# Convolution's result laid out by image, and max(x, 0) of the softplus moved from VectorE to ScalarE

## What was changed

The scratch tensor xc is stored as (image, channel, row, column). The convolution's store writes it from the same buffers, so that one partition's 3,584 bytes go to 16 places of 224 bytes. The loads of the dt phase and of combine read a channel of one image as one piece of 12,544 bytes, where they read 56 rows of 224 bytes. In the dt phase the softplus pass is split: ScalarE writes max(v, 0) from psT to the dt ring right after Abs, and VectorE adds ln to it in place. TensorE's refill of psT and the waits for room in the dt ring now hang on ScalarE's pass.

```diff
@@ conv_phase
-        orows = xc_dram.rearrange("c h b w -> (c h) b w")
+        orows = xc_dram.rearrange("b c h w -> (c h) b w")
@@ dt_phase, sync
-                sp.dma_start(x[s][:, 0], xc_dram[0:128, :, b, :]).then_inc(xl[s], 16)
+                sp.dma_start(x[s][:, 0], xc_dram[b, 0:128]).then_inc(xl[s], 16)
                 for k in range(2):
-                    sp.dma_start(x[s][64 * k:64 * k + 64, 1], xc_dram[128:DI, :, b, :]).then_inc(xl[s], 16)
+                    sp.dma_start(x[s][64 * k:64 * k + 64, 1], xc_dram[b, 128:DI]).then_inc(xl[s], 16)
@@ dt_phase, tensor
                 pe.wait_ge(raw_ready, after(q))
-                pe.wait_ge(dt_ready, room(q, 2))
+                pe.wait_ge(pos_ready, room(q, 2))
@@ dt_phase, scalar
+            def positive(b, s, i, m):
+                q = b * M + m
+                r, half = place(m, DR)
+                act.wait_ge(u_ready, room(q, 2 * DR - 1))
+                if m % NCH % 2 == 0:
+                    act.wait_ge(dt_stored[r], 48 * stores_before(b, m, DR) + 48)
+                act.activation(dt[:, r, :, half], psT[:, m % 2, :, 0:CH], ACT.Relu).then_inc(pos_ready, 1)
...
-            pipeline(act, B, [(2, log), (1, magnitude), (0, project), (1, exponential), (16, load_packed), (18, high), (20, middle), (1, plus_one)], M)
+            pipeline(act, B, [(2, log), (1, magnitude), (1, positive), (0, project), (1, exponential), (16, load_packed), (18, high), (20, middle), (1, plus_one)], M)
@@ dt_phase, vector, softplus
                 v.wait_ge(log1p_ready, after(q))
-                v.wait_ge(u_ready, room(q, 2 * DR - 1))
-                if m % NCH % 2 == 0:
-                    v.wait_ge(dt_stored[r], 48 * stores_before(b, m, DR) + 48)
-                v.scalar_tensor_tensor(dt[:, r, :, half], psT[:, m % 2, :, 0:CH], 0.0, ln[:, m % 2], ALU.max, ALU.add).then_inc(dt_ready, 1)
+                v.wait_ge(pos_ready, after(q))
+                v.tensor_tensor(dt[:, r, :, half], dt[:, r, :, half], ln[:, m % 2], ALU.add).then_inc(dt_ready, 1)
@@ combine_phase
-                    sp.dma_start(x[s][:].rearrange("p (h w) -> p h w", w=W), xc_dram[s * C:(s + 1) * C, :, b, :]).then_inc(loaded[s], 16)
+                    sp.dma_start(x[s][:].rearrange("p (h w) -> p h w", w=W), xc_dram[b, s * C:(s + 1) * C]).then_inc(loaded[s], 16)
@@ program
-    xc = scratch("xc", (DI, H, B, W))
+    xc = scratch("xc", (B, DI, H, W))
```

More of the change, by code:

```diff
@@ L930, in dt_phase @@
         abs_ready = p.sem("abs_ready")
+        pos_ready = p.sem("pos_ready")
         exp_ready = p.sem("exp_ready")
@@ L1057, in _ @@
         def _(act):
-            for sem in (raw_ready, abs_ready, exp_ready, w1_ready, ln_ready, hi_ready, mid_ready):
+            for sem in (raw_ready, abs_ready, pos_ready, exp_ready, w1_ready, ln_ready, hi_ready, mid_ready):
                 act.sem_inc(sem, AHEAD)
```

## What the kernel has to compute

```
xc = silu(depthwise_conv7x7(xp) + dw_b)                 # B x 192 x 56 x 56
for each of 4 directions (rows, columns, and both reversed):
    raw = x_proj_w[k] @ xc                               # 6 + 16 + 16 rows: dt, B, C
    dt  = softplus(dt_proj_w[k] @ raw[dt] + dt_proj_b[k])
    u   = dt * xc
    h[t] = exp(-exp(A_log) * dt[t]) * h[t-1] + u[t] * B[t]
    y[t] = sum over states of C[t] * h[t]
ys = sum of the 4 y, brought back to pixel order, + (sum of D) * xc
```

## The kernel as it stood

| what | before |
|---|---|
| median time | 27,653.55 us |
| the profiled execution, its time and its span | 27,626.79 us, span 27,624.8 us |
| mean granted TensorE clock | 0.931 |
| busy over the span | PE 77%, DVE 81%, ACT 46%, POOL 55% |
| convolution phase, first to last store to xc | 3,784.2 to 4,752.7 us |
| dt phase, first to last softplus pass | 4,799.7 to 6,759.3 us |
| dt phase, one ScalarE pass | Abs 1,285 ns, Exp 1,323 ns, 1 + e 1,415 ns, Ln 1,324 ns, raw 628 ns |
| dt phase, VectorE's subtraction in SBUF (L1139) | 1,552 ns |
| combine phase, first load to last store issued | 21,782.9 to 22,408.7 us |
| combine phase, VectorE's two passes | 3,481 ns and 5,966 ns, 32 times each |

### Its profile

How to read it: one execution, slowest core, us unless ns; L and a number is a source line. 1 busy time by engine, 2 the same in 40 slices (tenths; PEclk the granted TensorE clock), 3 DMA queues, 4 the chain that set the end, 5 groups by cost and what they waited for, 6 DMA issues and landing times. The chain is left out here.

```text
span 27624.8 us, 288146 instructions
## 1 busy us (share of the span) xinstructions
PE 21176.3 (77%) x72027; PEld 10648.8 (39%) x72027; DVE 22340.2 (81%) x22077; ACT 12696.9 (46%) x16279; POOL 15255.8 (55%) x8804
## 2 busy tenths in 40 slices
PE   6888899666777777777777777777777458978888
PEld 2333344222333333333333333333333123575585
DVE  7777620777999999999999999999999753466676
ACT  1222331665444444444444444444444235546556
POOL 1222100001999999999999999999999421002003
PEclk9999999877999999999999999999999779988988
DMA  1000353777888888888888888888888993345435
GB/s 40 15 11 15 74 126 99 210 212 211 198 199 199 195 198 197 199 196 198 197 196 200 196 199 196 199 199 197 199 197 199 205 237 98 97 94 88 110 78 88
DMA packets 2232983, 4321.95 MB, mean 156 GB/s; under 512 B 883639, under 2 KB 1156823, under 8 KB 2185850
## 3 DMA queue, kind: packets, MB, share of 16 engines
q1 hardware_dynamic: 2195546, 4162.02, 66.9%
q10 hardware_dynamic: 36096, 147.74, 1.6%
HBM read 3507.55 MB, written 801.75 MB: 156 GB/s over the span
## 5 line engine op out<-in xcount | busy, mean ns | idle before, releaser
L1508 POOL TENSOR_TENSOR scan_c_then_hc<-scan_h,scan_c_then_hc 128x784 f32<-128x784 f32 x6144 | 11218.3, 1850 | 626.4 <-DVE scan_h L1477 622.3
L1365 PE MATMUL scan_psY<-scan_c_then_hc,scan_ident 128*128 128x512 f32 (+1 forms) x24576 | 9006.4, 499 | 11.0 <-ACT scan_y L1422 9.7
L1477 DVE TENSOR_TENSOR_SCAN scan_h<-scan_da,scan_h,scan_psB 128x784 f32<-128x784 f32 x3456 | 6232.1, 1830 | 0.0
L1412 ACT ACTIVATE scan_da<-scan_dt,scan_at 128x784 f32<-128x784 f32 x4608 | 4345.5, 943 | 3851.4 <-DVE scan_h L1477 3851.4
L1365 PEld LDWEIGHTS scan_psY<-scan_c_then_hc,scan_ident 128*128 128x128 f32 x24576 | 4404.5, 193 | 3725.8 <-issue 3048.5
L1352 PE MATMUL scan_psB<-scan_brow,scan_sel 96*128 96x512 bf16 (+1 forms) x12288 | 2900.3, 338 | 3779.9 <-DVE scan_h L1477 3566.1
L1500 POOL TENSOR_TENSOR scan_b_then_db<-scan_u,scan_b_then_db 128x784 f32<-128x784 f32 x1536 | 2847.5, 1854 | 4139.6 <-ACT scan_b_then_db L1400 4139.2
L1458 DVE TENSOR_TENSOR scan_psB<-scan_u,scan_psB 128x784 f32<-128x784 f32 x4608 | 4287.4, 959 | 309.6 <-PE scan_psB L1352 258.8
L1352 PEld LDWEIGHTS scan_psB<-scan_brow,scan_sel 96*128 96x128 bf16 x12288 | 845.6, 98 | 5806.9 <-DVE scan_h L1477 5319.6
L1400 ACT ACTIVATE scan_b_then_db<-scan_psB 128x784 f32<-128x784 f32 x1536 | 1266.1, 824 | 2731.4 <-PE scan_psB L1352 2446.5
L646 DVE SCALAR_TENSOR_TENSOR l_psD<-l_grid,l_wdw,l_psD 128x896 f32<-128x896 f32 (+1 forms) x1920 | 1984.9, 1039 | 587.6 <-PE l_psD L451 530.6
(11 more groups left out here) (246 smaller groups left out, 25682.2 us busy)
## 6 DMA issues: line engine op xcount, KB each, us to landing
scan_c_then_hc<-bc_rows SPq DMA_DIRECT2D x3072, 784.0 KB, 9.0
scan_dt<-dt SPq DMA_DIRECT2D x384, 392.0 KB
scan_u<-u SPq DMA_DIRECT2D x384, 392.0 KB
dt<-dt_dt SPq DMA_DIRECT2D x96, 896.0 KB, 3.9
u<-dt_u SPq DMA_DIRECT2D x96, 896.0 KB, 5.8
spectrum_y<-first_step SPq DMA_DIRECT2D x64, 1218.0 KB
y<-scan_y ACTq DMA_DIRECT2D x192, 392.0 KB, 8.6
scan_brow<-b_rows SPq DMA_DIRECT2D x384, 147.0 KB
```

Source lines behind the costliest of these rows:

```text
L1365: mm = pe.matmul(psY[:, lo:hi], ident[:], hc[:, i % CR, lo:hi], start=n == 0 and d == 0, stop=n == NS - 1)
L1412: act.activation(out, dt[d][:, t0:t0 + SC], ACT.Exp, bias=0.0, scale=at[d][:, n:n + 1]).then_inc(da_ready, 1)
L1477: dve.tensor_tensor_scan(h[:, n, way], decay[:, way], db[:, way], 0.0 if c == 0 else h[:, n, last:last + 1], ALU.mult, ALU.add).then_inc(h ...
L1508: pool.tensor_tensor(c, h[:, n], c, ALU.mult).then_inc(hc_ready, 1)
```

## Measured

The kernel now needs 1.1% less time.

The changed kernel takes 27,310.58 us (median of 4 runs, 27,298.25 to 27,391.8) against 27,653.62 us before (median of 4). The ratio of the two is 0.9892, with a 95% interval of 0.9869 to 0.9916: about 300 us less, 65 us either way.

The account below looks back on a forecast made before the run. The prediction took the psT loop to hold dt, DMA to bound combine and PE to fill convolution. It summed 27,650 - 230 - 130 + 10 = 27,300 us, range 27,120 to 27,500.

Parts of the forecast that it names:

- the terms of 230, 130 and -10 us: Forecast changes by stage: dt 230 us less, combine 130 us less, convolution 10 us more.
- The loop through psT: dt phase: PE refills psT only after DVE's softplus two steps back, 630 us of waiting; releasing after ACT's max opens it.
- The size in the dt phase, 230 us: dt phase: a step falls from 8.8 to about 7.7 us; with x loads in long rows, 230 us less.
- The part of the layout in the dt phase: dt phase: x loads in long rows hold up the u stores less; counted within the 230 us, no size of its own.
- Combine, 130 us: Combine: DMA bounds; short pieces would be up to 374 of 632 us, but bytes and DVE's 302 us remain; 130 us less.
- the price of a short piece, 35 ns: Taken from the xp store: 5,376 pieces of 224 bytes in 11.7 us, about 35 ns each on one of 16 engines.
- VectorE's 321 us of waiting in combine: Combine: DVE waits 321 us for data, nearly all of it for x in 224-byte pieces.
- Convolution, +10 us: Convolution: 1,792 short pieces a pair, about 3.9 us, inside a 10.2 us pair that PE fills; 10 us added.
- The feared way to a slower time, 27,750 us: ACT's longer dt chain takes back the opened loop, short convolution stores add 190 us; about 27,750 us; slower given 0.03.

## Afterwards

### Why the prediction was right, and what in it was off

The forecast was 27,300 us, faster; 27,310.58 us was measured, ratio 0.9892 (0.9869 to 0.9916). The main cause is the release of the PSUM tiles in the dt phase by ScalarE's pass instead of VectorE's last one. With nothing but TensorE's wait put back on VectorE's last pass, the dt phase of the changed kernel goes from 1,798 to 2,056 us. That the total came within 11 us is in part luck: the terms of 230, 130 and -10 us were 201, 63 and 0 in the profiled pair, 45 us came from the scan phase, which the forecast left out, and the medians lie 343 us apart where the two profiled executions lie 305 apart.

- **The loop through psT: right.** The forecast read it from TensorE's 630 us of waiting for VectorE and VectorE's 320 us of waiting for the 1 + e pass. Both fell as told: TensorE's to nothing (it now waits 463 us for ScalarE's raw tile instead), VectorE's to 111 us. It was also right that VectorE's own work does not shrink; its last pass takes 1,556 ns in SBUF against 1,552 ns from PSUM.
- **The size in the dt phase, 230 us: a little high.** The phase went from 1,999 to 1,798 us, 201 us less, or, between the first and last pass of VectorE, from 8.79 us a step to 7.90 us where 7.7 was forecast. (A step of 7.7 us would by itself save 243 us in 224 steps, so the forecast's 230 us left nothing for the long rows.) ScalarE, which grew from 1,324 to 1,587 us of busy time, did become a second engine near its limit: VectorE still waits 111 us for it, and 155 us for u stores.
- **The part of the layout in the dt phase: right in kind, not priced.** With the layout alone the phase took 1,962 us, with the split alone 1,872 us, with both 1,798 us. Long rows for x are worth 37 us to the old loop and 74 us to the opened one. The wait for u stores holds both: it went from 142 to 106 us in the old loop, and from 225 to 155 us in the opened one. SyncE needed 5.5 us to issue one of the 32 longer x loads in short pieces and 0.6 us in long rows; that this delayed the u stores behind them is likely, and not shown by a run of its own.
- **Combine, 130 us: the term that was mis-sized; 63 us was measured.** The step that failed took the price of a short piece, 35 ns on one of the 16 engines, from the landing time of another store that moves pieces of 224 bytes. That time has the moving of the bytes themselves in it (an estimate: 1,176 KB at combine's 270 GB/s take 4.5 of the 11.7 us), and the stores of z were issued right behind it. What a piece costs over a long row can be worked out from the DMA share: 1.08 of 634 us before and 0.97 of 572 us after are 685 and 555 us of the 16 engines, 130 us for 172,032 pieces, or 12 ns each. In convolution the share of a 1,000 us stretch rose by 0.13 with 161,280 more pieces, 13 ns each. The dt phase with the layout alone changed went from 0.73 of 1,999 us to 0.66 of 1,962 for 229,376 pieces, 11 ns each. (These are estimates from rounded shares.) And the 130 us of engine time gave only 63 us of phase, as the bytes took over: with the load of xc left out, the phase fell to 431 us at 268 GB/s, against 270 with it. Whether the DMA engines or the two buffers that the loads wait for hold the rate at that is open. Between profiles the phase varies: 556 to 589 us in four kernels with long rows, 626 to 635 us in three with short ones, 57 us between the means.
- **VectorE's 321 us of waiting in combine, read as nearly all for x: not so.** The x load is the last of a tile's loads, so the wait for all of them stands under its name. With no x load at all VectorE still waited 110 us, for y.
- **Convolution, +10 us: none came.** TensorE fills the phase with 983 of 1,001 us. The store's landing went from 3.6 to 4.7 us behind it, and the phase stayed at 968.5 us between its first and last store.
- **The feared way to a slower time, 27,750 us, did not come.** It had ScalarE's longer chain take back the opened loop, and short stores add 190 us to convolution. (Its two terms, with combine's 130 us, add up to 27,710 us.) The chain's cost is real while the loop is closed: with TensorE's old wait and the new pass, the dt phase took 2,056 us, 94 us more than with the old softplus in the same layout. With the loop open, 111 us of VectorE's waiting for ScalarE are left.
- **What was not foreseen: the scan phase, 45 us shorter.** None of its code is changed, but ScalarE's code before it is longer. At each of the 46 returns to the start of its loop, TensorE waited about 3 us (144.5 us in all) for a ScalarE that had itself stood idle; in the changed kernel that wait is gone. Only 45 us of it came back as time, about 1 us a turn; GpSimd stands idle at the same 46 returns in the changed kernel, 154.6 us in all. The kernel with 154 idle increments added before the dt phase had the waits again, 211 more packets in the instruction queue, and a scan of 14,943 us against 14,908. A shift of 102 instructions in the kernel before left the waits; the change itself shifts that code by 90, so this run did not meet the same place, and which places are free of the stall stays open. This gain, by chance, made up for most of what combine fell short.

The Trainium skill bears on two of these points. The Trainium skill, "DMA: Bandwidth & Descriptors" (Specifications), asks for transfers of at least 512 bytes for line rate. The traces agree that pieces of 224 bytes cost more, with 11 to 13 ns each over the long rows as the estimated size. The Trainium skill, "Runtime: NRT & Kernel Launch" (Instruction fetch mechanics), says that instructions are refilled in blocks of 256 and that a taken branch whose target is outside the loaded window stalls the engine. The traces agree with a stall at the branch: the waits stand at the 46 returns of the loop, and the kernels that have them moved 199 to 211 more packets in the instruction queue. No run here shows the block of 256: ScalarE's stalls were there in the kernel before and with its scan code 102 and 244 instructions later, and absent with it 90 later.

### What to carry to other kernels

Where several engines pass work round a small ring of PSUM buffers, look at who gives the buffer back: an engine that waits 630 us for a release two steps old marks a loop, and an early copy out of PSUM by the engine that reads it first anyway can open it, even when the total work grows. Price a piece by the DMA shares of two stretches that differ only in the pieces, and not by a landing time, and ask what limits the phase once the pieces are gone. A wait for several loads stands under the name of the last one. Compare untouched phases too, since added code can move their stalls.

### What the runs showed of the hardware

Adding code to one phase moved the time of another: a loop of 47 turns and 14.9 ms took 35 to 49 us more than in the changed kernel when ScalarE stalled at the 46 returns to its start. The stall shows as idle time that ends in "issue" (time in which the engine waited for nothing that the profile shows). The start of one turn in the two timelines, ScalarE alone, kernel before and then changed kernel (start us, us, engine, line; in brackets the idle time before it):

```profile
7439.88 0.82 ACT L1400 ACTIVATE scan_b_then_db<-scan_psB 128x784 f32<-128x784 f32 x1 [6.19 <-issue]
```

```profile
7230.38 0.82 ACT L1407 ACTIVATE scan_b_then_db<-scan_psB 128x784 f32<-128x784 f32 x1 [1.45 <-PE scan_psB L1359]
```

The same instruction of the scan stands after 6.19 us of idle time in the one and 1.45 us in the other. In the changed kernel GpSimd, which works on what this instruction wrote, has the stall in its place; ScalarE was done at 7,231.2 us:

```profile
7235.32 1.84 POOL L1507 TENSOR_TENSOR scan_b_then_db<-scan_u,scan_b_then_db 128x784 f32<-128x784 f32 x1 [3.63 <-issue]
```

TensorE's 3 us at a return cost the phase only about 1 us; that GpSimd's own stall covers the rest is the likely reason, and no run takes it away to show it. The count of the instruction queue (q14) told the two kinds apart in all eight profiles: 1,193 to 1,205 packets where TensorE's waits were there, 994 where they were not. Between the kernel before and the changed one that is 9.77 against 8.14 MB, or 35 KB for each of the 46 returns.
